# Triangular-inverse rounds on only the columns that still change, the last tile's normalisation and rounding on VectorE, and a new instruction order

## What was changed

1. Rounds: after round `j` the first `10 * (j + 1)` columns of each 40 are final. The matmuls of a round and the subtraction after it now cover columns `at:` alone, 30, 20 and 10 of 40 in the three rounds. The first 10 columns of `W`, which are those of `Pm`, are copied by a new ScalarE instruction, once for each head and pair. The number of matmuls and their weights stay.
2. Last tile: `norm1(4)`, `rounded(4)` and `integers(4)` go from ScalarE to VectorE.
3. The lists of all four compute engines are in a new order throughout, with the same steps otherwise.

```diff
+            def first_columns(h, u):
+                act.wait_ge(p_copied[h], u + 1)
+                if u > 0:
+                    act.wait_ge(o_done[h], u)
+                act.activation(W[h][:, :, 0:BL], Pm[h][:, :, 0:BL], ACT.Copy).then_inc(w_first[h], 1)
...
-                dve.tensor_tensor(W[h][:, :, :], Pm[h][:, :, :],
-                                  HOME[h][0:ROWS, 0, 0:NCP * TP].rearrange("p (n t) -> p n t", t=TP),
+                at = BL * (j + 1)
+                dve.tensor_tensor(W[h][:, :, at:], Pm[h][:, :, at:],
+                                  HOME[h][0:ROWS, 0, 0:NCP * TP].rearrange("p (n t) -> p n t", t=TP)[:, :, at:],
                                   ALU.subtract).then_inc(w_made[h], 1)
...
+            def last_norm1():
+                n, r = NT - 1, TAIL
+                dve.wait_ge(rs_made[0], len(GROUPS))
+                dve.tensor_scalar(h1[0:r, n, :], PX[n], mv1[0:r, n, 0:1], rs1[0:r, n:n + 1],
+                                  ALU.subtract, ALU.mult).then_inc(last_h1, 1)
+
+            def last_rounded():
+                n, r = NT - 1, TAIL
+                dve.wait_ge(q_step, 2 * len(GROUPS))
+                dve.tensor_scalar(hr[0:r, n, :], h1[0:r, n, :], rqs[0:r, n:n + 1], MAGIC, ALU.mult, ALU.add).then_inc(last_h1, 1)
...
             inverse(2, 0)
-            integers(1)
-            centre(2, 0)
+            last_norm1()
             clip(0)
+            largest(4)
             clip(1)
-            largest(4)
             q_scale(2)
+            last_rounded()
             scaled(0)
             clip(2)
+            scaled(1)
             clip(3)
-            scaled(1)
             stats2(0)
+            integers(4)
+            moments(0, 1)
...
-                        mm = pe.matmul(HOME[h][r, 0, n * TP:(n + 1) * TP], Zm[h][r, n, :], moving[r, n, :], start=True, stop=True)
+                        mm = pe.matmul(HOME[h][r, 0, n * TP + at:(n + 1) * TP], Zm[h][r, n, :], moving[r, n, at:], start=True, stop=True)
...
             def output(h, u):
                 pe.wait_ge(w_made[h], 3 * u + 3)
+                pe.wait_ge(w_first[h], u + 1)
```

More of the change, by code:

```diff
@@ L265, in vit_layer @@
         w_made = [sem(f"w_made{h}") for h in range(2)]
+        w_first = [sem(f"w_first{h}") for h in range(2)]
         osb_made = [sem(f"osb_made{h}") for h in range(2)]
@@ L391, in with_bias @@
                     gp.wait_ge(tail_loaded, 16 * 4)
-                gp.wait_ge(h1_made, n + 1)
+                if n < NT - 1:
+                    gp.wait_ge(h1_made, n + 1)
+                else:
+                    gp.wait_ge(last_h1, 1)
                 r = rows_of(n)
@@ L413, in _ @@
             o_normed(0, 1)
+            o_normed(1, 1)
+            o_scale(1, 2)
+            o_normed(1, 2)
             o_scale(0, 2)
             o_normed(0, 2)
-            o_scale(1, 2)
-            o_normed(1, 2)
             o_normed_half(0)
@@ L578, in _ @@
             copy_xp(2, 1, 0)
+            copy_xp(3, 0, 0)
             tap0(2, 0)
-            copy_xp(3, 0, 0)
+            silu(0, 0)
+            silu(1, 0)
+            copy_xp(0, 0, 1)
             copy_xp(3, 1, 0)
             tap0(3, 0)
-            copy_xp(0, 0, 1)
-            silu(0, 0)
+            copy_xp(1, 0, 1)
+            square_q(0, 0)
             copy_xp(0, 1, 1)
             silu(2, 0)
+            copy_xp(2, 0, 1)
+            tap0(0, 1)
             silu(3, 0)
-            silu(1, 0)
-            copy_xp(1, 0, 1)
             copy_xp(1, 1, 1)
@@ L603, in _ @@
             tap0(4, 0)
-            silu(1, 1)
             silu(0, 1)
             copy_xp(0, 0, 2)
+            silu(1, 1)
             copy_xp(0, 1, 2)
+            tap0(0, 2)
             copy_xp(1, 0, 2)
+            copy_xp(1, 1, 2)
             silu(2, 1)
-            copy_xp(1, 1, 2)
             copy_xp(2, 0, 2)
-            square_q(0, 1)
[L613 to L617, removed]
-            copy_xp(4, 0, 1)
-            square_q(1, 1)
-            silu(4, 0)
-            tap0(2, 2)
+            copy_xp(2, 1, 2)
+            tap0(1, 2)
+            silu(3, 1)
+            copy_xp(3, 0, 2)
+            tap0(2, 2)
+            square_q(0, 1)
+            silu(4, 0)
+            copy_xp(3, 1, 2)
+            square_q(1, 1)
+            copy_xp(4, 0, 1)
+            tap0(3, 2)
+            copy_p(0, 0)
+            copy_xp(4, 1, 1)
+            copy_p(1, 0)
+            silu(1, 2)
             copy_xp(0, 0, 3)
+            first_columns(1, 0)
+            tap0(4, 1)
             silu(0, 2)
[L624 to L628, removed]
             copy_xp(0, 1, 3)
             copy_xp(1, 0, 3)
+            square_q(0, 2)
             copy_xp(1, 1, 3)
-            tap0(4, 1)
+            tap0(1, 3)
+            tap0(0, 3)
             copy_xp(2, 0, 3)
+            first_columns(0, 0)
+            copy_xp(2, 1, 3)
+            copy_xp(3, 0, 3)
             silu(2, 2)
[L635 to L638, removed]
+            silu(3, 2)
+            square_o(1, 0)
+            copy_o(1, 0)
             square_o(0, 0)
-            square_o(1, 0)
-            silu(3, 2)
-            copy_o(1, 0)
+            tap0(2, 3)
             copy_o(0, 0)
-            copy_xp(3, 0, 3)
-            tap0(2, 3)
+            copy_xp(3, 1, 3)
+            square_q(1, 2)
+            tap0(3, 3)
             copy_xp(4, 0, 2)
-            square_q(1, 2)
-            square_q(0, 2)
             silu(4, 1)
-            copy_xp(3, 1, 3)
+            copy_p(0, 1)
             copy_p(1, 1)
@@ L653, in _ @@
             tap0(4, 2)
-            tap0(3, 3)
-            silu(0, 3)
-            copy_p(0, 1)
             copy_xp(4, 0, 3)
             silu(4, 2)
+            first_columns(0, 1)
             copy_xp(4, 1, 3)
+            silu(0, 3)
+            first_columns(1, 1)
             tap0(4, 3)
+            gate(1, 0)
             gate(0, 0)
+            silu(3, 3)
             gate(0, 1)
-            gate(1, 0)
-            silu(2, 3)
+            silu(1, 3)
             square_o(0, 1)
             copy_o(0, 1)
-            silu(1, 3)
+            gate(1, 1)
             square_o(1, 1)
-            gate(1, 1)
+            silu(2, 3)
+            copy_o(1, 1)
             square_q(0, 3)
-            silu(3, 3)
-            copy_o(1, 1)
+            square_q(1, 3)
             copy_p(0, 2)
-            square_q(1, 3)
+            gate(1, 2)
+            silu(4, 3)
+            copy_p(1, 2)
+            gate(1, 3)
             gate(0, 2)
+            first_columns(1, 2)
             gate(0, 3)
[L677 to L680, removed]
+            first_columns(0, 2)
             copy_p(0, 3)
+            first_root()
             copy_p(1, 3)
-            first_root()
+            first_columns(1, 3)
+            square_o(0, 2)
             square_o(1, 2)
-            square_o(0, 2)
+            copy_o(0, 2)
+            first_columns(0, 3)
             copy_o(1, 2)
-            copy_o(0, 2)
             square_half(0)
-            square_half(1)
             copy_half(0)
             o_root(0)
+            square_half(1)
+            copy_half(1)
             o_root(1)
-            copy_half(1)
             deviation(0, 0)
             norm1(0)
+            norm1(1)
             deviation(1, 0)
-            norm1(1)
             norm1(2)
@@ L704, in _ @@
             integers(2)
-            norm1(4)
             rounded(3)
             integers(3)
-            rounded(4)
-            integers(4)
             deviation(0, 1)
             norm2(0)
+            deviation(1, 1)
             norm2(1)
-            deviation(1, 1)
             deviation(2, 1)
@@ L1047, in late_norm2 @@
                                   ALU.subtract, ALU.mult).then_inc(late_res_made, 1)
+            sub_start(0)
             tap(0, 1, 0)
+            tap(0, 2, 0)
+            softplus_max()
+            tap(0, 3, 0)
             keep_rows(0)
[L1051 to L1054, removed]
             softplus_sum()
@@ L1059, in _ @@
             tap(1, 3, 0)
-            make_beta()
[L1061 to L1067, removed]
+            split_alpha()
+            tap(2, 1, 0)
+            scan(1, 0)
+            tap(2, 2, 0)
+            tap(2, 3, 0)
+            tap(3, 1, 0)
+            tap(3, 2, 0)
+            out_weights()
+            tap(3, 3, 0)
+            make_beta()
             scan(0, 0)
-            split_alpha()
+            tap(0, 1, 1)
+            decayed(0, 0)
             decayed(1, 0)
-            decayed(0, 0)
+            tap(0, 2, 1)
             tap(1, 1, 1)
-            tap(0, 1, 1)
+            block_scales(0)
             tap(1, 2, 1)
-            block_scales(0)
-            tap(1, 3, 1)
             scaled_block(0)
-            out_weights()
-            tap(0, 2, 1)
             tap(2, 1, 1)
+            spread(0, 0)
+            spread(1, 0)
+            tap(3, 1, 1)
+            tap(2, 2, 1)
             tap(0, 3, 1)
[L1082 to L1085, removed]
             tap(2, 3, 1)
             sub_product(9, 0)
```

(187 more changed lines are left out.)

195 lines of the change are left out of this document (87 added, 108 removed).

## The program it belongs to

```python
def step(state, inp):
    q_t, k_t, v_t, a_t, b_t = inp
    retained = jnp.einsum('bhvk,bhk->bhv', state, k_t)
    rk = retained[..., None] * k_t[:, :, None, :]
    vk = v_t[..., None] * k_t[:, :, None, :]
    state = a4 * (state - b4 * rk) + b4 * vk
    return state, jnp.einsum('bhvk,bhk->bhv', state, q_t)
...
h = _layernorm(h + attention(h))
x_scale = jnp.maximum(jnp.max(jnp.abs(h), -1, keepdims=True), 1e-6) / 127.0
x_q = jnp.clip(jnp.round(h / x_scale), -128, 127).astype(jnp.int8)
f = (x_q @ weight_q.T) * x_scale * weight_scale + bias
h = _layernorm(h + f)
```

## The kernel as it stood

| what | value |
|---|---|
| measured time | 177.87 us |
| profiled execution, its own time | 178.07 us |
| its span | 176.3 us |
| TensorE busy | 162.1 us (92%) |
| VectorE busy | 140.5 us (80%) |
| ScalarE busy | 79.4 us (45%) |
| GpSimd busy | 43.8 us (25%) |
| chain that ended last, by engine | TensorE 88%, VectorE 7%, issue 2%, ScalarE 2% |

### Its profile

One profiled execution on the slowest core, in us unless ns is written; L12 is line 12 of the kernel. 1 busy time (PEld: TensorE's weight loads), 2 busy tenths in 40 slices (PEclk: granted clock), 3 DMA queues, 4 the chain that ended last, 5 costly groups with the idle time before them and its releaser, 6 DMA issues.

```text
span 176.3 us, 6444 instructions
## 1 busy us (share of the span) xinstructions
PE 162.1 (92%) x2688; PEld 120.2 (68%) x2688; DVE 140.5 (80%) x358; ACT 79.4 (45%) x156; POOL 43.8 (25%) x49
## 2 busy tenths in 40 slices
PE   7999999999999899999999999999989899996530
PEld 2777685587657676677788668798578787984210
DVE  0121399999999999998999999899989386478893
ACT  2000698892838606036951542832121440505932
POOL 8200000003400015000005990000380609314350
PEclk9999999999999999999999999999999999999655
DMA  5999990000000000000000000000000000000004
GB/s 126 299 288 281 355 318 7 0 4 2 6 0 0 4 4 0 4 4 0 6 4 4 4 0 4 6 6 4 0 4 4 4 4 4 4 2 2 0 0 138
DMA packets 7027, 8.37 MB, mean 47 GB/s; under 512 B 1439, under 2 KB 5487, under 8 KB 6999
## 3 DMA queue, kind: packets, MB, share of 16 engines
q1 hardware_dynamic: 6373, 7.87, 14.6%
q10 hardware_dynamic: 626, 0.10, 0.3%
HBM read 7.36 MB, written 0.61 MB: 45 GB/s over the span
## 4 chain that ended last, share of the span: by engine, by line
PE 88%; DVE 7%; issue 2%; ACT 2%; DVEq 0%
PE PA L1390 25%; PE PA L1401 5%; PE PS L1528 4%; PE PY L1528 4%; PE PR L1477 4%; PE PA L1368 4%; PE PS L1368 4%; PE PR L1469 3%; PE PR L1493 3%; PE PS L1460 3%; PE PY L1460 3%; PE PA L1485 2%; PE PR L1581 2%; PE PA L1564 2%; PE PY L1539 2%
## 5 line engine op out<-in xcount | busy, mean ns | idle before, releaser
L745 DVE SCALAR_TENSOR_TENSOR conv<-xp,tap_sb,conv 128x592 f32<-128x592 f32 x60 | 48.9, 828 | 2.9 <-ACT conv L452 2.8
L443 ACT ACTIVATE xp<-PA 128x296 f32<-128x296 f32 x40 | 16.4, 418 | 44.3 <-PE PA L1390 35.5
L362 POOL TENSOR_TENSOR kn<-n,half_c 104x16 f32<-104x16 f32 x4 | 13.4, 3360 | 56.4 <-DVE n L817 56.4
L368 POOL TENSOR_TENSOR onrm<-omean,mhalf_c 104x8 f32<-104x8 f32 x6 | 11.0, 1837 | 57.5 <-DVE omean L925 57.5
L1390 PE MATMUL PA<-hT,wk_sb 128*128 128x296 f32 x64 | 18.8, 427 | 0.0
L1390 PE MATMUL PA<-hT,wq_sb 128*128 128x296 f32 x64 | 18.6, 423 | 0.1
L452 ACT ACTIVATE conv<-xp,tap_sb 128x592 f32<-128x592 f32 x20 | 15.6, 788 | 0.3
L1390 PEld LDWEIGHTS PA<-hT,wq_sb 128*128 128x128 f32 x64 | 11.4, 189 | 5.2 <-issue 2.3
L1390 PEld LDWEIGHTS PA<-hT,wk_sb 128*128 128x128 f32 x64 | 11.3, 189 | 4.3 <-issue 1.2
L468 ACT ACTIVATE KQ<-conv 128x592 f32<-128x592 f32 x16 | 10.9, 702 | 0.0
L873 DVE TENSOR_TENSOR tri<-tri,tmp 104x144 f32<-104x144 f32 (+8 forms) x36 | 9.8, 273 | 0.6
(11 more groups left out here) (192 smaller groups left out, 334.7 us busy)
## 6 DMA issues: line engine op xcount, KB each, us to landing
x_sb<-xT SPq DMA_DIRECT2D x12, 144.0 KB, 3.2
wk_sb<-wk SPq DMA_DIRECT2D x4, 256.0 KB, 6.4
wq_sb<-wq SPq DMA_DIRECT2D x4, 256.0 KB, 6.5
wlin_sb<-wlin SPq DMA_DIRECT2D x6, 128.0 KB, 3.2
wv_sb<-wv SPq DMA_DIRECT2D x4, 128.0 KB, 6.5
wg_sb<-wg SPq DMA_DIRECT2D x4, 128.0 KB, 6.9
wo_sb<-wo SPq DMA_DIRECT2D x1, 512.0 KB, 7.2
out_rows<-res SPq DMA_DIRECT2D x2, 256.0 KB, 2.2
```

What stands on the lines that cost most here:

```text
L362: gp.tensor_tensor(kn[v % 2][:, :], n2[:, :], half_c[:, :], ALU.pow).then_inc(kn_made, 1)
L368: gp.tensor_tensor(onrm[h][:, :], omean[h][:, :], mhalf_c[0:ROWS, :], ALU.pow).then_inc(onrm_made[h], 1)
L443: act.activation(dst[:, half * HSEQ:(half + 1) * HSEQ, 0:T], PA[:, half, 0:HTOK].rearrange("p (n t) -> p n t", t=T), ACT.Copy).then_inc(xp ...
L745: dve.scalar_tensor_tensor(y_c, xp[c][:, j:j + NSEQ * TP].rearrange("p (n t) -> p n t", t=TP)[:, :, 0:T], tap_sb[:, i:i + 1], y_c, ALU.mul ...
```

## Timing with the edit

Run time went up by 3.2%.

The changed kernel takes 187.76 us (median of eleven; 182.07 to 194.83), the kernel before 177.87 us (median of ten; 177.26 to 181.29). The ratio is 1.032 with a 95% interval of 1.024 to 1.039; it is taken only from executions near each kernel's fastest, so of the changed kernel from those in which the clock was low for the shortest time, and the medians give 1.056. All fourteen executions of the changed kernel whose clock is recorded have a mean granted TensorE clock of 0.867 to 0.939; the profiled one before has 0.965. In both profiled executions the last 12 us run at half clock; the rest of the difference is clock lost earlier.

A forecast was written before the change was run, and what follows sets the result against it. TensorE was taken to set the time until about 161 us. From 177.9 us, 0.8 for fewer columns, 0.6 for shorter waits and 0.2 for the tail were subtracted, giving 176.3 us, range 172.8 to 178.2.

The forecast's parts named there:

- a list bound by TensorE: Until about 161 us TensorE sets the time, busy all 40 us from 80 to 120; only shorter TensorE work counts there.
- The named way to the other side: New order makes TensorE wait between rounds, and last integers, late on VectorE, hold the tail by 0.5 us: 178.6 us.
- What fewer columns save on TensorE: In the 24 rounds, 768 instructions gain at most about 2 to 3 ns each, 1.5 to 2 us; 0.8 us counted.
- VectorE's subtraction: After the rounds, 0.49 us at 320 elements; fewer elements save 0.1, 0.2 and 0.3, some 4 to 5 us over 24.
- Shorter waits for it: Rounds wait less for their W, bounded by 1.0 us of TensorE idle before the largest group; 0.6 us counted.
- The tail: Last tile leaves ScalarE's queue, but its integers wait on VectorE and transposes come no earlier; gain 0 to 0.3 us.
- The new order: Across the engines' lists, it shifts waits either way by perhaps a microsecond; counted as 0.

## Afterwards

### Why the prediction was wrong

The forecast was 176.3 us, a little faster than the 177.87 before, with a range of 172.8 to 178.2; measured was 187.76 us, slower.

**The main cause.** TensorE falls from 2.4 to 1.2 GHz in the middle of the changed kernel. In the profiled execution it is at half clock from 99.4 to 123.4 us, and the same piece of its list takes 24.6 us there against 13.7 us at full clock, in a kernel with the new order and the old rounds: 10.9 us lost, in an execution that took 10.1 us more than the profiled one before. All 14 executions have a mean clock of 0.867 to 0.939, against 0.965 in the profiled one before; where it fell in the other 13 is not recorded. Ahead of the fall TensorE does almost only small matmuls. When work over all 128 rows was repeated in the two stretches of small matmuls, the clock was 0.943 to 0.961 and the median 183.5 us with 4.2 us of added work; when as much (4.0 us) was repeated where TensorE is dense anyhow, the clock was 0.858 to 0.918 and the median 193.1 us.

**The step that failed: a list bound by TensorE was priced at a constant clock.** The prediction read from the window of 80 to 120 us that TensorE was busy for all 40 us, and priced every term by durations at full clock; the granted clock of 1.00 in the same row was taken for a constant, and a fall was no term of the sum. Without the fall the profiled execution would have taken some 177.3 us, inside the range: the fall alone carried it out. The change makes rounds lighter and puts them next to other small matmuls. Before, two full-width projections stand 3.0 us apart at this place, as the timeline before shows:

```profile
95.39 1.26 PE L1390 MATMUL PA<-hT,wv_sb 128*128 128x296 f32 x4
96.58 1.39 PE L1469 MATMUL PR<-ones,qsq 128*40 128x1 f32 x64
97.91 0.65 PE L1485 MATMUL PA<-cst,vT 128*104 128x128 f32 x4
98.39 1.16 PE L1390 MATMUL PA<-hT,wv_sb 128*128 128x296 f32 x4
```

After, the first stands at the same time with two rounds of 30 columns just ahead of it; a pause of 0.70 us and a round of 20 columns follow, and the second comes only at 101.1 us, 5.7 us behind the first, when the clock has fallen. The named way to the other side, waits between rounds and late integers, 178.6 us, had nothing of this, and the range ended at 178.2.

The Trainium skill, "TensorE: Matmul & The Clock Gate", section "Part 1: The HAM clock gate", says that the clock is gated by how busy the array has been, and that activity releases it. The traces agree in the two levels (granted clock 0.50 and 1.00), and in that added full-width work in the light stretches went with a higher clock (0.943 to 0.961 against 0.858 to 0.918). Its section "HAM oscillation — how this bites in real kernels" tells of falls behind idle gaps. The first fall here did have a pause of 0.70 us 2.1 us ahead of it. A fall at 135.1 us had no idle time ahead of it: in the changed kernel with one projection repeated TensorE was busy without a break from 130.8 us on, and the clock fell all the same. Here the measurement decides.

**What fewer columns save on TensorE: the bound was right, the term too large.** It was held to be little, 2 us at most and 0.8 counted, since a matmul with 1 column takes 23 ns and one with 40 takes 26. With the narrow rounds alone 128 of these instructions took 3.1 to 3.3 us at 10, 20 and 30 columns, and the six rounds of the first pair of heads together with what stands between went from 7.74 to 7.67 us, which is 0.3 us over the four pairs; the busy time of all round instructions went from 17.8 to 17.5 us. So some 0.3 of the 0.8 us were there. (The bound itself was added up a little low: 768 instructions at 2 to 3 ns are 1.5 to 2.3 us.) The same page of the Trainium skill, section "Wait — 56ns, not 53.3ns?", names a floor of about 25 ns for small matmuls. A floor is seen here, but lower: 32 instructions with 30 columns take 0.60 us from the start of one round to the start of the next (94.08 to 94.68 us in the changed kernel), 19 ns each, and 32 with 40 columns 0.61 us in the kernel before. Their inputs lie by turns on partitions 0 to 39 and 64 to 103. For these matmuls the measurement decides.

**VectorE's subtraction: right.** It was to save 4 to 5 us; 24 of them went from 0.48 us each (11.6 us) to 0.40, 0.32 and 0.23 (7.6 us), 4.0 us off an engine that doesn't set the end.

**Shorter waits for it: not there.** The sum counted 0.6 us, within the 1.0 us that TensorE stood idle ahead of the largest group of rounds. Only 0.6 of that was a wait for the subtraction, and with the narrow rounds alone it was 0.8. With the new order TensorE didn't wait for a subtraction ahead of any round, with narrow rounds or wide ones, but stood idle for 0.7 us at another place.

**The tail: right within 0.2 us.** It was to gain 0 to 0.3 us. From TensorE's last output matmul to the end both traces have 14.8 us: the last tile's norm moved off ScalarE, and its integers came no earlier (the transposes stand 7.8 us ahead of the end, 8.1 before).

**The new order: half right.** Counted as zero, and where the clock held it is: 177.72 to 178.55 us with the order and the tail alone, against 177.9. But four of ten such executions had a clock of 0.940 to 0.943 (182.07 to 183.22 us). With the narrow rounds alone two of four had 0.902 and 0.928 (187.69 and 185.28 us), the others took 175.92 and 176.25. Of 27 further executions of the kernel before none took over 180.8 us, though five of them had a clock of 0.946 or 0.947. So each part lost clock now and then, and the whole change did each time.

**What stays open.** Which of the two weighs more can't be told from four and ten executions. With 40, 30 and 30 columns in the rounds' matmuls the clock was low in three of four, and with the pause alone filled also in three of four. A trace shows one execution of each kernel, so where the clock fell in the others is not known. Why the executions of one program differ in this was not tried.

### What to carry to other kernels

Where TensorE is busy all the time, read the granted clock beside the busy share, and look at what stands in the stretches of small matmuls before making them smaller or moving full-width work out of them: a clock that holds at present is part of what the old order gives. A matmul of 10 columns took almost as long here as one of 40 (3.1 against 3.3 us for 128 instructions), so narrowing it had next to nothing to gain on TensorE. And when a fall is removed at one place, look at the clock over the whole span, as the next light stretch may take it over.

### What the runs showed of the hardware

- In the changed kernel with one projection repeated the clock fell with TensorE busy without a gap in the records: at 135.1 us, behind rounds of 20 and 10 columns, after which it stayed at half for 20 us. What ran in these 20 us had for the most part again been small matmuls.
- A fall at one place can hide another. With one projection repeated the fall at 99.4 us went away and one at 135.1 us appeared; with four projections repeated near 50 us both came, at 104.9 and 149.2 us, and that execution took 200.4 us.
- One program takes quite different times by how long its clock is low: 175.9 to 187.7 us with the narrow rounds alone, in four executions.
- The clock stayed at half for 24 us in the profiled execution of the changed kernel, from 99.4 to 123.4 us, with TensorE busy throughout.
- Repeating 4.2 us of work over all 128 rows in the light stretches left the changed kernel 4.2 us faster at the median (183.54 against 187.76), and level by the fastest executions.
